# Attention scores on 64-row halves of TensorE's array, with unpadded keys and the causal mask as two 64-row products

### Which function is being tuned?

```python
scores = jnp.einsum('bhtd,bhsd->bhts', q, k) / scale
scores = jnp.where(causal, scores, -jnp.inf)
probs = jax.nn.softmax(scores, axis=-1)
attn = jnp.einsum('bhts,bhsd->bhtd', probs, v)
...
x = _layernorm(x + _L0_attn_ref(...), axis=-1)   # with rope, 4 key/value groups
x = _layernorm(x + _L0_ffn_ref(...), axis=-1)    # gelu, 128 -> 512 -> 128
x = _layernorm(x + _L1_attn_ref(...), axis=-1)
x = _layernorm(x + _L1_ffn_ref(...), axis=-1)    # gated, four layers
```

### What does the change do?

The key buffers lose the dimension that held a zero half for each head. A score product now takes only its own head's rows (48 for the maxima, 51 for the scores) at partition 0 or 64 in both operands; heads 0 and 2 of a group lie on the lower half and heads 1 and 3 on the upper. The mask product becomes two products over 64 rows on the same half as the score product that they add to: one over the first 64 rows of the identity and the mask, and one over the last 64 rows, on the columns that these rows can mask (all of the 128 columns in the first, 64 in the second). Heads that share a bank (`heads` = 2) are now j and j + 2, and the narrowest diagonal blocks hold two heads instead of four, so that each chunk has one more max block. Identity and mask come in by four more transfers, two to each half, and the clears of the zero halves and of the query buffers are gone.

```diff
-    return full + [(i, j, n, c, (i + 1) * P) for i, n in ((0, 4), (1, 2), (2, 1), (3, 1)) for j in range(0, 4, n)]
+    return full + [(i, j, n, c, (i + 1) * P) for i, n in ((0, 2), (1, 2), (2, 1), (3, 1)) for j in range(4 // n)]
...
-        mask_ts = sb("mask_ts", [P, P], BF16)
+        halves = sb("halves", [P, 2, 2 * P])
+        tri = sb("tri", [P, 2, 2 * P], BF16)
+        pick = [tri[:, 0, 0:P], tri[:, 1, 0:P]]
+        mask = [tri[:, 0, P:], tri[:, 1, P + P // 2:]]
         Qn = sb("Qn", [P, 2, 3 * CH], BF16)
-        Kn = sb("Kn", [P, 2, 2, 3 * CH], BF16)
+        Kn = sb("Kn", [P, 2, 3 * CH], BF16)
         Qr = sb("Qr", [P, 2, CH], BF16)
-        Kr = sb("Kr", [P, 2, 2, T], BF16)
+        Kr = sb("Kr", [P, 2, T], BF16)
...
-                    load(K[ROWS * h:ROWS * h + MROW, :, h, k * CH:(k + 1) * CH], k_quad, g, h, k, landed)
+                    load(K[ROWS * h:ROWS * h + MROW, :, k * CH:(k + 1) * CH], k_quad, g, h, k, landed)
...
-            pool.memset(Qn[:, :, :], 0.0).then_inc(s_cst, 1)
-            pool.memset(Qr[:, :, :], 0.0).then_inc(s_cst, 1)
...
-            def rest_of_keys(h, part):
-
-                p0, rows, value = ((ROWS * (1 - h), ROWS, 0.0), (ROWS * h + ROWS // 2, ROWS // 2, 1.0))[part]
-                pool.wait_ge(s_cst, 7 + 2 * h + part)
-                pool.memset(Kr[p0:p0 + rows, :, h, :], value).then_inc(s_cst, 1)
+                pool.memset(Kr[ROWS * h + ROWS // 2:ROWS * (h + 1), :, :], 1.0).then_inc(s_cst, 1)
...
+                p0 = ROWS * (j0 % 2)
...
                 for h in range(heads):
-                    j = j0 + h
+                    a = j0 // 2 + h
                     dst = MX[:, b % RING, h * width:(h + 1) * width]
-                    mm = pe.matmul(dst, Q[:, j // 2, at + i * P:at + (i + 1) * P],
-                                   K[:, j // 2, j % 2, k * CH:k * CH + width], start=True, stop=k < c)
+                    mm = pe.matmul(dst, Q[p0:p0 + MROW, a, at + i * P:at + (i + 1) * P],
+                                   K[p0:p0 + MROW, a, k * CH:k * CH + width], start=True, stop=k < c)
                     if k == c:
-                        mm = pe.matmul(dst[:, i * P:(i + 1) * P], ident16[:, :], mask_ts[:, :], start=False, stop=True)
+                        for half_, n0 in enumerate((0, P // 2)):
+                            mm = pe.matmul(dst[:, i * P + n0:(i + 1) * P], pick[half_][p0:p0 + ROWS, :],
+                                           mask[half_][p0:p0 + ROWS, :], start=False, stop=half_ == 1)
                 mm.then_inc(s_max, 1)
...
+                p0 = ROWS * (j % 2)
                 for tile, t0, col in tiles:
-                    mm = pe.matmul(bank[:, col:col + CH - t0], K[:, j // 2, j % 2, tile * P:(tile + 1) * P],
-                                   Q[:, j // 2, at + t0:at + CH], start=True, stop=True)
+                    mm = pe.matmul(bank[:, col:col + CH - t0], K[p0:p0 + MROW + 3, j // 2, tile * P:(tile + 1) * P],
+                                   Q[p0:p0 + MROW + 3, j // 2, at + t0:at + CH], start=True, stop=True)
                 mm.then_inc(s_st, 1)
...
+            for h in range(2):
+                for from_ in range(2):
+                    act.dma_start(halves[ROWS * h:ROWS * (h + 1), from_, :],
+                                  pack[ROWS * from_:ROWS * (from_ + 1), FIRST_END:MASKS_END]).then_inc(s_masks, 16)
...
-                    dve.reduce_max(maxp[:, c % 2, 4 * i + j:4 * i + j + heads, k],
+                    dve.reduce_max(maxp[:, c % 2, 4 * i + j:4 * i + j + 2 * heads - 1:2, k],
...
-            for h in range(2):
-
-                dve.memset(Kn[ROWS * (1 - h):ROWS * (2 - h), :, h, :], 0.0).then_inc(s_c16, 1)
...
+                    dve.tensor_copy(ident16[:, :], w("ident")).then_inc(s_c16, 1)
+                    dve.tensor_copy(tri[:, :, :], halves[:, :, :]).then_inc(s_c16, 1)
```

More of the change, by code:

```diff
@@ L41 @@
 EPS = 1e-5
-FIRST = ["Wq", "Wqs", "Wk", "Wks", "Wv", "ident"]
-FIRST_W = [D, D, D, D, D, P]
+FIRST = ["Wq", "Wqs", "Wk", "Wks", "Wv"]
+FIRST_W = [D, D, D, D, D]
 VEC = ["bq", "bqs", "bk", "bks"]
-MASKS = ["mask_ts"]
+MASKS = ["ident", "mask_ts"]
+MASKS_W = [P, P]
 REST = ["Wo", "W1", "W2", "Wq1", "Wk1", "Wv1", "Wo1", "A", "B", "H1", "H2", "W3"]
@@ L58, in offsets @@
     first = at
-    for n in MASKS:
-        off[n] = (at, P)
-        at += P
+    for n, w in zip(MASKS, MASKS_W):
+        off[n] = (at, w)
+        at += w
     for n, w in list(zip(REST, REST_W)) + [(n, KH) for n in COLS]:
@@ L64, in offsets @@
         at += w
-    return off, first, first + P * len(MASKS), at
+    return off, first, first + sum(MASKS_W), at
 OFF, FIRST_END, MASKS_END, PACK_W = offsets()
@@ L380, in _ @@
                     if L == 0 and k == 0:
-                        sp.wait_ge(s_c16, 2)
-                        sp.wait_ge(s_cst, 7)
+                        sp.wait_ge(s_cst, 5)
                     stored(L, k)
@@ L387, in _ @@
                 if L == 0:
-                    sp.wait_ge(s_cst, 11)
+                    sp.wait_ge(s_cst, 7)
                 for k in range(NC - 1):
@@ L408, in _, with last_rows @@
         def _(pool):
-            pool.memset(Qn[:, :, :], 0.0).then_inc(s_cst, 1)
-            pool.memset(Qr[:, :, :], 0.0).then_inc(s_cst, 1)
             pool.memset(mhalf[:, :], -0.5).then_inc(s_cst, 1)
             pool.memset(Vq[:, :, :, :], 0.0).then_inc(s_cst, 1)
-            pool.wait_ge(s_cst, 4)
+            pool.wait_ge(s_cst, 2)
             pool.memset(Vq[:, :, :, HD:HD + 1], 1.0).then_inc(s_cst, 1)
             for h in range(2):
+                pool.wait_ge(s_cst, 3 + h)
+                pool.memset(Kn[ROWS * h + ROWS // 2:ROWS * (h + 1), :, :], 1.0).then_inc(s_cst, 1)
+            def last_rows(h):
                 pool.wait_ge(s_cst, 5 + h)
-                pool.memset(Kn[ROWS * h + ROWS // 2:ROWS * (h + 1), :, h, :], 1.0).then_inc(s_cst, 1)
-            pool.wait_ge(s_cst, 7)
-            def rest_of_keys(h, part):
-                p0, rows, value = ((ROWS * (1 - h), ROWS, 0.0), (ROWS * h + ROWS // 2, ROWS // 2, 1.0))[part]
-                pool.wait_ge(s_cst, 7 + 2 * h + part)
-                pool.memset(Kr[p0:p0 + rows, :, h, :], value).then_inc(s_cst, 1)
+                pool.memset(Kr[ROWS * h + ROWS // 2:ROWS * (h + 1), :, :], 1.0).then_inc(s_cst, 1)
             def add_bias(phase, name, c):
@@ L518, in first_values @@
                     take_values(L, 0, k)
+            pool.wait_ge(s_cst, 5)
             for c in range(NC):
                 split_keys(0, c)
-                pool.wait_ge(s_k3, c + 1)
-                rest_of_keys(*divmod(c, 2))
-                pool.wait_ge(s_cst, 8 + c)
+                if c < 2:
+                    pool.wait_ge(s_k3, c + 1)
+                    last_rows(c)
+                    pool.wait_ge(s_cst, 6 + c)
             first_values(0)
@@ L827, in _ @@
                 project(0, c)
-            pe.wait_ge(s_c16, 4)
+            pe.wait_ge(s_c16, 2)
             for L in range(2):
@@ L1124, in mlp1 @@
                             normalise(3 * NC + c)
-            for h in range(2):
-                dve.memset(Kn[ROWS * (1 - h):ROWS * (2 - h), :, h, :], 0.0).then_inc(s_c16, 1)
-            dve.wait_ge(s_w1, 32)
-            dve.tensor_copy(ident16[:, :], w("ident")).then_inc(s_c16, 1)
             for c in range(NC):
@@ L1133, in _ @@
                 if c == 1:
-                    dve.wait_ge(s_masks, 16)
-                    dve.tensor_copy(mask_ts[:, :], w("mask_ts")).then_inc(s_c16, 1)
+                    dve.wait_ge(s_masks, 80)
+                    dve.tensor_copy(ident16[:, :], w("ident")).then_inc(s_c16, 1)
+                    dve.tensor_copy(tri[:, :, :], halves[:, :, :]).then_inc(s_c16, 1)
             third_part(0, NC - 1)
```

### Where does the old version spend its time?

One profiled execution on the slowest core, in us unless ns is written; L12 is line 12 of the kernel. 1 busy time (PEld: TensorE's weight loads), 2 busy tenths in 40 slices (PEclk: granted clock), 3 DMA queues, 4 the chain that ended last, 5 costly groups with the idle time before them and its releaser, 6 DMA issues.

```text
span 1176.5 us, 22670 instructions
## 1 busy us (share of the span) xinstructions
PE 1105.9 (94%) x6752; PEld 450.2 (38%) x6752; DVE 830.1 (71%) x1624; ACT 697.2 (59%) x1368; POOL 176.8 (15%) x327
## 2 busy tenths in 40 slices
PE   6689999899999999997799999999999999899996
PEld 3232333333333334464233333333333334445544
DVE  7999888788878884337998888888888854400402
ACT  2155667677767778744356777677677778421320
POOL 7400002011100221312100020002011300100000
PEclk9699999999999999999999999999999999999998
DMA  5640000001010100005300010100001000000000
GB/s 190 222 174 15 29 22 15 19 27 35 2 33 13 34 2 2 2 1 188 102 1 28 16 35 7 36 21 15 15 28 34 1 2 1 1 0 1 19 0 18
DMA packets 37719, 41.33 MB, mean 35 GB/s; under 512 B 4208, under 2 KB 35952, under 8 KB 37488
## 3 DMA queue, kind: packets, MB, share of 16 engines
q1 hardware_dynamic: 36080, 32.79, 9.1%
q10 hardware_dynamic: 1536, 7.29, 1.7%
HBM read 26.03 MB, written 13.63 MB: 34 GB/s over the span
## 4 chain that ended last, share of the span: by engine, by line
PE 77%; DVE 15%; issue 3%; ACT 2%; DMA 1%; SPq 1%; POOL 0%; ACTq 0%; POOLq 0%; DVEq 0%
PE OT L642 21%; PE ST L624 18%; PE MX L596 17%; DVE maxp L1028 12%; PE ST L822 9%; PE MX L759 2%; PE MX L599 2%; ACT work L887 2%; PE ST L773 1%; PE MX L706 1%; PE ST L811 1%; PE MT L607 1%; DVE X L1072 1%; PE OT L751 1%; PE MT L727 1%
## 5 line engine op out<-in xcount | busy, mean ns | idle before, releaser
L1028 DVE TENSOR_REDUCE maxp<-MX 128x1 f32<-128x512 f32 (+3 forms) x1120 | 683.0, 668 | 102.8 <-PE MX L596 51.7
L887 ACT ACTIVATE work<-ST 128x512 f32<-128x512 f32 (+1 forms) x1152 | 580.9, 575 | 267.2 <-PE ST L624 263.1
L642 PE MATMUL OT<-work,Vq 128*32 128x512 f32 (+3 forms) x2560 | 294.7, 542 | 1.6 <-POOL work L464 1.6
L596 PE MATMUL MX<-Kn,Qn 128*128 128x512 bf16 (+3 forms) x768 | 252.0, 352 | 24.4 <-DVE maxp L1028 14.7
L624 PE MATMUL ST<-Qn,Kn 128*128 128x512 bf16 (+3 forms) x768 | 218.9, 341 | 9.8 <-issue 5.3
L596 PE MATMUL MX<-Kr,Qr 128*128 128x512 bf16 (+3 forms) x512 | 178.3, 363 | 4.0 <-DVE maxp L1028 3.7
L624 PE MATMUL ST<-Qr,Kr 128*128 128x512 bf16 (+3 forms) x512 | 156.4, 360 | 2.0 <-ACT work L887 0.5
L596 PEld LDWEIGHTS MX<-Kn,Qn 128*128 128x128 bf16 x768 | 74.7, 98 | 179.4 <-DVE maxp L1028 149.4
L822 PE MATMUL ST<-work,W 128*128 128x512 f32 x256 | 110.2, 592 | 0.0
L624 PEld LDWEIGHTS ST<-Qn,Kn 128*128 128x128 bf16 x768 | 70.7, 98 | 86.4 <-ACT work L887 40.5
L461 POOL TENSOR_TENSOR waited<-mhalf 128x4 f32<-128x4 f32 x96 | 19.0, 198 | 555.7 <-ACT work L887 555.7
(11 more groups left out here) (114 smaller groups left out, 623.3 us busy)
## 6 DMA issues: line engine op xcount, KB each, us to landing
Kr<-k_all SPq DMA_DIRECT2D x64, 96.0 KB, 2.3
Qn<-q_all SPq DMA_DIRECT2D x48, 96.0 KB, 2.3
Kn<-k_all SPq DMA_DIRECT2D x48, 96.0 KB, 2.3
W<-pack ACTq DMA_DIRECT2D x1, 3658.0 KB, 15.5
q_all<-O SPq DMA_DIRECT2D x8, 384.0 KB, 2.7
k_all<-O SPq DMA_DIRECT2D x8, 384.0 KB, 3.3
q_all<-O SPq DMA_DIRECT2D x8, 256.0 KB, 3.0
k_all<-O SPq DMA_DIRECT2D x8, 256.0 KB, 3.3
```

The lines of the kernel that those rows point to most:

```text
L596: mm = pe.matmul(dst, Q[:, j // 2, at + i * P:at + (i + 1) * P], K[:, j // 2, j % 2, k * CH:k * CH + width], start=True, stop=k < c)
L642: mm = pe.matmul(OT[32 * j:32 * j + 32, t0:CH], Vq[:, tile, j, :], probs[:, u % SLOTS, j, col:col + CH - t0], start=(tile == 0), stop=(u i ...
L887: act.activation(probs[:, u % SLOTS, j, 0:WIDTH[u]], ST[:, (4 * u + j) % RING, 0:WIDTH[u]], ACT.Exp).then_inc(s_exp, 1)
L1028: dve.reduce_max(maxp[:, c % 2, 4 * i + j:4 * i + j + heads, k], MX[:, b % RING, 0:heads * width].rearrange("p (h n) -> p h n", h=heads), ...
```

### How fast was the old version?

| | |
|---|---|
| time, median of 3 | 1177.39 us (1176.26 to 1177.72) |
| span of the profiled execution | 1176.5 us |
| TensorE products (PE) | 1105.9 us busy, 94% |
| TensorE weight loads (PEld) | 450.2 us, 38% |
| VectorE (DVE) | 830.1 us, 71% |
| ScalarE (ACT) | 697.2 us, 59% |
| GpSimd (POOL) | 176.8 us, 15% |
| chain that ended last | PE 77%, DVE 15%, issue 3%, ACT 2% |

### What was expected?

VectorE was to bound the attention loops at 2.5 us a step. Gains of 36, 33 and some 8 us (layer ends), with added max blocks and dropped clears cancelling, gave 1177 - 77 = 1100 us, range 1068 to 1142 us.

### Faster or slower?

Slower: a run takes 3.2% more time than it did.

The kernel with the change takes 1216.12 us (median of 4, 1208.03 to 1221.10) against 1177.2 us: a ratio of 1.0321, with an interval of 1.0276 to 1.0365. It is slower by 3.2%.

A forecast was written before the change was run, and what follows sets the result against it.

The forecast's parts named there:

- The term of the gain: Attention loops: overlapping row halves cut TensorE's step from 2.8 to about 2.0 us, gaining 36 and 33 us in two stretches.
- the two main stretches: Attention-loop stretches of 360 and 400 us, forecast to take 324 us (36 us gained) and 367 us (33 us gained).
- The ceiling of VectorE itself: Attention loops: VectorE's four maxima bound a step at 2.5 us, with VectorE taken as busy for 94% of the time.
- The way to the other side that the prediction named: Halves do not overlap; 512 mask products add 0.03 to 0.06 us apiece to full TensorE, near 1200 us; slower 0.19.

The follow-up runs named there:

- run 0: Not a follow-up run: in "run 0 1 1 0" and "run 0 0 1 1" the verb precedes the order of row halves, 0 lower and 1 upper.
- an added product: Changed kernel with one product of 128 rows and 512 columns added in each step: 1262.2 us, ratio 1.0705; with two, 1305.5 us, ratio 1.1084.

### Why was the prediction wrong?

**The main cause of the measured outcome.** The change makes the kernel slower because TensorE's clock, once it has fallen to 1.2 GHz, comes back late while the score products work on 48 and 51 rows of a half. With the change the lower level lasts 215 us of the span, before 38 us. With the same products laid over all 64 rows of their halves, same columns and same time at full clock, the kernel took 1188.7 us instead of 1216.1, and the mean clock was 0.95 instead of 0.911. That run shows the cause for 27 of the 39 us lost: it moved the rows, and the clock and the time followed. Why fewer rows at work keep the clock low is not shown.

- **The step that failed: the clock was taken as given.** The forecast of 1100 us counted columns and overlap at full clock, since the trace before shows 1.00 and 0.99 in the attention loops, and had no term for a change of the clock. In both kernels TensorE stands still for 2.5 to 3.2 us where the loop of the first layer turns. Before, with products over 128 rows, the clock there stayed full once and was at half for 3.4 us once; with the change it was at half for 10.2 us each time. The same step of the same kernel (step 15 of a group's 36) takes 2.90 us at full clock and 4.96 us at half. In the first steps of each layer (0 to 9) the clock was at half for 3 of 86 us before and for 88 of 102 us with the change, which costs 15.6 us.

- **Idle time on TensorE is a smaller part at most.** With all products on one half TensorE was busy for 421.64 of 422 us, and the clock stayed at half throughout; that kernel took 1734 us. With products over 128 rows, but shortened so that TensorE was idle about as long as with the change, the clock was 0.964, the lower level lasted 81 us (38 us before, 215 us with the change), and the kernel took 1124.8 us.

- **It is not that the mask became two products.** With the mask as one product over 128 rows among the products on halves the kernel took 1350.4 us: the two 64-row products are the cheaper way. What they cost by themselves was not measured.

- **The term of the gain was too large as well, and it is the larger part of the miss.** The forecast was 116 us too low. The kernel with all 64 rows has 27 of them back; 89 us are left between it and the forecast. The forecast had TensorE's step fall from 2.8 to 2.0 us and VectorE busy for 94% of the loops, a gain of 69 us in the two main stretches. At full clock steps 21 to 35 of a group went from 44.1 to 42.5 us, 4% where the forecast had 8 to 10%, with VectorE at 90% (38.29 of 42.50). At that rate the two stretches of 360 and 400 us would have given some 28 us even without a fall of the clock, an estimate from these two rows, before and then after (length; busy time of TensorE, its weight loads, VectorE, ScalarE and GpSimd; the granted clock third from the end):

```profile
649.70:693.80 44.10, 43.95 (x283) 15.10 (x282) 38.34 (x70) 31.86 (x64) 3.79 (x10) 1.00 0.09 25
```

```profile
668.30:710.80 42.50, 37.97 (x300) 12.30 (x301) 38.29 (x72) 31.83 (x65) 3.79 (x10) 1.00 0.09 25
```

The products do overlap where neighbours lie on different halves, but the order of the queue puts them there only in part. In most plain steps the halves of the eight score and max products run 0 1 1 0, sums, 1 0 0 1: four of six neighbouring pairs differ, and steps 31 and 32 went from 2.83 to 2.50 us, which is VectorE's four maxima of 0.62 us. In steps 10 to 14 they run 0 0 1 1, sums, 0 0 1 1: two of six differ, and steps 11 and 12 took 2.89 and 2.84 us both before and after. Steps 21 to 30, three of them with diagonal blocks, took 30.7 us together before and 30.1 after. The ceiling of VectorE itself was sized rightly: with the shortened products it reached 93%.

In step 12 of a group the trace of the kernel after shows a score and a max product of the same half, one behind the other:

```profile
744.53 0.39 PE L629 MATMUL ST<-Qn,Kn 51*128 51x512 bf16 x1 [0.33 <-ACT work L892]
744.76 0.38 PE L598 MATMUL MX<-Kr,Qr 48*128 48x512 bf16 x1
```

They start 0.23 us apart, as in the kernel before.

- **The way to the other side that the prediction named was not the one that came.** It had the halves not overlapping and the mask filling a full TensorE, near 1200 us. That the time came near this figure is chance: the halves do overlap, in part, and TensorE is not full.

- **What stays open.** Some 8 us of the profiled loss go with longer waits that the profile does not explain. In the second layer TensorE's stall at the loop's turn grew from 1.0 and 1.15 us to 2.7 and 2.8 us, and one of some 2.5 us was added about 20 us later. VectorE waits on nothing that the profile shows for 1.4 us in all before, and for 8.2 us with the change:

```profile
DVE maxp L1028 <- issue: 1.4, 4, 0.4
```

```profile
DVE maxp L1038 <- issue: 8.2, 5, 3.7
```

These waits are still there with all 64 rows (stalls of 2.8 and 3.0 us, then 2.5 us twice). In the profiled executions that kernel stays 5.7 us behind the one before: it loses some 8 us by the waits and 8 us in the layers' first steps, at half clock for 46 us there, and gains 9.5 us in steps 21 to 35. Why the waits grew was not tried, and the clock's time at half that is left there was not taken apart. Nor does the number of rows explain everything: with the mask as one product over 128 rows the clock fell further, to 0.839, and stayed at half for 47.8 us behind a stall of 2.8 us. An order of the queue that puts all neighbours on different halves was not tried.

### What carries over to other kernels?

Zeros that pad a contraction can be worth their place. In this kernel a product over fewer rows took the same time at full clock, but the clock came back later, so look at the granted clock in the stretches behind every stall, not only at its mean. When products are put on halves of the array, try them with the rows of each half filled (the zero rows cost TensorE no time here: 42.4 us against 42.5), and look at whether neighbours in the queue really alternate between the halves. Before counting on another engine as the next limit, ask whether the queue that is relieved still waits in order: an added product that costs its full price tells that it does.

### What was not expected of the hardware?

- The granted clock can stay at 1.2 GHz for 422 us while TensorE is busy for 421.64 of them, with its score, max and mask products over 48 to 64 rows of one half; in the same kernel it was at 1.00 for a stretch of 45 us with the same products, and TensorE as busy (44.55 us).
- Behind stalls of 2.4 to 3.2 us in the attention loops the clock was at half for 0 or 3.4 us with products over 128 rows (2.77, 2.50 us) and with shorter such products (3.06, 2.78 us), for 6.8 or 10.2 us with overlapping products over 48 and 51 rows (six stalls), for 423 us with these on one half (2.70 us), and for 0 or 3.4 us with overlapping products over 64 rows (six stalls).
- One 128-row mask product in place of two 64-row ones, among products on halves, cost 134 us in all, and the mean clock went from 0.911 to 0.839.
